# Two attentions and routed experts on eight cores: mask products as steps of their own, routing's intermediates in PSUM, another order of steps

## The chip, the cores and the metric

The kernel runs on the 8 cores of one Trainium2 chip. Each core takes 4 of the 32 sequences of 256 tokens, with 128 channels each, and no core exchanges data with another. The metric is the device time of the slowest core in microseconds. Units are the four sequences of a core.

## The reference

```python
x = L0_attn_x                                   # (32, 256, 128)
x = layernorm(x + attention_A(x))               # 16 heads of 8, rotary embedding, biases, no mask
x = layernorm(x + ffn(x))
# ffn:
x = x + attention_B(layernorm(x, ln1_w))        # 16 heads of 8, causal
logits = xf @ router_w                          # 8 experts, xf = layernorm(x, ln2_w)
rw, sel = top_k(softmax(logits), 2); rw = rw / rw.sum()
h = gelu(einsum('nc,ecf->enf', xf, w1e))        # 256 hidden channels an expert
x = x + sum over the two chosen experts of rw * (h @ w2e)
```

## The kernel before

The whole core's work is written as a list of steps, `ORDER`. A step is a stage, a name, a unit and at times a chunk: stage A is the first attention, B the causal one, M the experts, W the weights and fillers. Each of the engines, and SP's queue of transfers, walks the same list and issues its own part of each step (lines 368 to 960). So moving a step moves it in the in-order queues of all engines that take part in it. What an engine waits for is written out as semaphores.

The steps that matter here:

- `in`: TensorE transposes the tokens, ScalarE copies the high float16 part to SBUF (L531), VectorE writes the low part (L871).
- `qk`, `split`, `pack`: queries and keys in high and low parts. SP's queue brings them into groups of 32 partitions by three transfers (L388); part 0 needs the high parts, parts 1 and 2 the low ones.
- `max`, 8 chunks a unit: TensorE makes scores of two heads (L671) into two banks of PSUM; VectorE reduces them to row maxima (L897 for A, L900 for B). In B, two more products add the causal mask behind the scores (L675). `mt` turns the maxima and SP brings them into the queries' rows.
- `exp`, 8 chunks a unit: transposed scores (L703), ScalarE's exponential (L552), and in B GpSimd's causal select (L464).
- `pv`, `ut`, `ot`, `proj`, `z`: attention output, its turns (L730, L594), the projection, the sum with the residual and its statistics on VectorE (L919 to L828), the power on GpSimd (L470), the normalisation on VectorE (L832).
- `M logits`, `rank`, `tanh`, `route`, `turn`: router logits (6 products of 8 columns), ScalarE's copy (L559), the rank of each expert by comparisons on VectorE (L938 to L944), the share of the first two by a tanh, and the gates in high and low parts (L948 to L950), which TensorE turns (L767).
- `M up`, `gate`, `cut`, `down`: hidden layer in four blocks of 4x128 channels (12 float16 products of 256 columns a block, L589), gelu (L568), times the gate (L957), cut into a high part (L577) and a low part on GpSimd in `CUT_PIECES` pieces (L493), and the product with `w2` (24 of 128 columns, L589). The last block of each unit, and the last two of unit 3, skip the cut and multiply in float32 (L799).
- `W split 3` prepares `w1` and the router on ScalarE (L521, L523) and VectorE (L864, L866), `W split 4` prepares `w2` on GpSimd (L480, L485) and ScalarE (L527). `W load` issues weight transfers on SP, `W vals` clears on GpSimd. `W busy` is 6 products of a constant on TensorE with no reader (L620).
- `M end`: last normalisation and the store.

`places` (L122) gives PSUM's eight banks to the steps in the order of the list, the pair or bank whose last use is the longest ago, and notes for each step which earlier readers TensorE must wait for. `closing` and `opens` describe steps that share a bank over several entries of the list (`pv` in twos, `down` in fours): the bank is open from the first to the last. At L602 TensorE waits for those readers.

## Time and profile before

| | us |
|---|---|
| median of 3 runs | 191.64 |
| lowest, highest | 189.12, 200.24 |
| the profiled execution, its time | 187.59 |
| its span on the slowest core (core 1) | 185.9 |
| spans of the eight cores | 182.8 to 185.9 |

| engine, busy in the span | us | share |
|---|---|---|
| TensorE | 168.6 | 91% |
| VectorE | 152.8 | 82% |
| ScalarE | 113.4 | 61% |
| GpSimd | 97.8 | 53% |

A page of the profile has strips: the span in 40 equal slices (4.65 us here), each digit the busy share in tenths, and in the strip of the clock the granted clock of TensorE in tenths of 2.4 GHz, so that 5 is 1.2 GHz. Views of the trace add busy time by stretch, waits with what ended them, a timeline by engine and the chain of work that ended last. PE is TensorE, DVE VectorE, ACT ScalarE, POOL GpSimd. The span of an execution is a little shorter than its time: the program's start and end lie around it.

### The profile page before, as it was taken

The numbers are of one execution on the slowest core, as the hardware profiler recorded it, in microseconds if no ns is written. First come the engines' busy times: TensorE is split into PE (matmuls) and PEld (weight loads), VectorE is DVE, ScalarE is ACT, GpSimd is POOL, SyncE is SP. The second block draws the span as 40 slices with busy tenths as digits, with TensorE's granted clock in tenths as the row PEclk, the third lists the DMA queues.
The fourth block names the chain that finished last, engine by engine and source line by source line (L and its number), as shares of the span: only waits on it lengthen the run. The fifth ranks groups of instructions, "written<-read, shape, count | busy, mean of one in ns | idle before, by whom it ended". The sixth has DMA issues, their size and how long they took to land.

```text
span 185.9 us, 5010 instructions; the slowest of 8 cores (182.8 to 185.9 us)
## 1 busy us (share of the span) xinstructions
PE 168.6 (91%) x2015; PEld 110.4 (59%) x2015; DVE 152.8 (82%) x303; ACT 113.4 (61%) x178; POOL 97.8 (53%) x158
## 2 busy tenths in 40 slices
PE   8688788898999999999999769989999999999990
PEld 6465344434335465445556334547898988989980
DVE  7899999999479989986979998699899778356463
ACT  3220166678448859689799835798784475666400
POOL 6188980260500320516599593396197756785611
PEclk9999999998559999999999975999999999999998
DMA  5553103047100202005002000000000010000011
GB/s 151 159 164 88 58 2 91 0 105 166 46 5 0 85 5 88 0 20 171 17 0 64 29 0 4 1 4 0 4 0 4 2 30 4 0 4 0 4 42 42
DMA packets 12081, 7.70 MB, mean 41 GB/s; under 512 B 1929, under 2 KB 11914, under 8 KB 12058
## 3 DMA queue, kind: packets, MB, share of 16 engines
q1 hardware_dynamic: 11770, 7.06, 13.5%
q10 hardware_dynamic: 288, 0.33, 0.7%
q8 instruction: 16, 0.26, 0.6%
q14 instruction: 7, 0.06, 0.1%
HBM read 3.65 MB, written 0.52 MB: 22 GB/s over the span
## 4 chain that ended last, share of the span: by engine, by line
PE 62%; DVE 24%; DMA 4%; issue 4%; POOL 2%; SPq 2%; ACT 1%; POOLq 0%; DVEq 0%; ACTq 0%
PE psum L589 20%; DVE mx L897 13%; PE psum L720 13%; PE psum L703 7%; PE psum L675 5%; PE psum L671 5%; PE psum L799 3%; DMA proj_as<-in_proj_a 3%; DVE z L832 2%; PE psum L775 2%; PE psum L594 2%; PE psum L742 2%; PE psum L730 2%; DVE rot L880 2%; DVE w1s L866 2%
## 5 line engine op out<-in xcount | busy, mean ns | idle before, releaser
L552 ACT ACTIVATE pt<-psum 128x1024 f32<-128x1024 f32 (+1 forms) x64 | 57.1, 918 | 19.1 <-PE psum L703 18.9
L897 DVE TENSOR_REDUCE mx<-psum 128x4 bf16<-128x1024 f32 x32 | 37.2, 1220 | 4.4 <-PE psum L671 4.4
L493 POOL TENSOR_TENSOR cuts<-hid,cuts 128x256 f16<-128x256 f32 x44 | 28.3, 676 | 13.1 <-ACT cuts L577 12.9
L720 PE MATMUL psum<-pt,v 128*32 128x256 f32 (+1 forms) x512 | 33.8, 389 | 0.5 <-ACT pt L552 0.5
L900 DVE TENSOR_REDUCE mx<-psum 128x6 bf16<-128x768 f32 x32 | 29.8, 954 | 5.4 <-PE psum L675 5.2
L470 POOL TENSOR_TENSOR rstd<-ve,halfc 128x2 f32<-128x2 f32 (+1 forms) x12 | 9.8, 814 | 39.4 <-DVE ve L924 29.6
L957 DVE TENSOR_TENSOR hid<-hid,psum 128x1024 f32<-128x1024 f32 x16 | 19.2, 1218 | 11.7 <-ACT hid L568 7.3
L671 PE MATMUL psum<-qk 31*128 31x256 f16 (+1 forms) x256 | 23.3, 274 | 4.9 <-DVE mx L900 2.2
L464 POOL TENSOR_SCALAR_AFFINE_SELECT pt<-pt 128x512 f32<-128x512 f32 x32 | 19.8, 636 | 13.6 <-ACT pt L552 13.2
L703 PE MATMUL psum<-qk 32*128 32x256 f16 (+1 forms) x256 | 22.7, 272 | 2.5 <-DVE mx L897 2.4
L568 ACT ACTIVATE hid<-psum 128x1024 f32<-128x1024 f32 x16 | 16.2, 1021 | 11.1 <-PE psum L589 4.9
L589 PE MATMUL psum<-xs,w1s 128*128 128x256 f16 x192 | 22.9, 273 | 0.0
L720 PEld LDWEIGHTS psum<-pt,v 128*32 128x32 f32 x512 | 15.2, 116 | 12.7 <-issue 6.0
L589 PEld LDWEIGHTS psum<-xs,w1s 128*128 128x128 f16 x192 | 18.3, 98 | 2.4 <-issue 0.2
L671 PEld LDWEIGHTS psum<-qk 31*128 31x128 f16 x256 | 7.8, 95 | 15.2 <-issue 3.9
L589 PE MATMUL psum<-w2h,cuts 128*128 128x128 f16 x264 | 16.3, 219 | 0.0
L703 PEld LDWEIGHTS psum<-qk 32*128 32x128 f16 x256 | 7.5, 95 | 14.7 <-issue 7.9
L589 PEld LDWEIGHTS psum<-w2h,cuts 128*128 128x128 f16 x264 | 15.2, 98 | 0.8 <-POOL cuts L493 0.2
L675 PE MATMUL psum<-masks,big 128*128 128x256 f16 x64 | 13.5, 295 | 0.0
L577 ACT ACTIVATE cuts<-hid 128x1024 f16<-128x1024 f32 x11 | 11.5, 1056 | 2.9 <-DVE hid L957 2.9
L450 POOL TENSOR_TENSOR qs<-rot 128x256 f16<-128x256 f32 x7 | 5.1, 748 | 10.2 <-DVE rot L880 10.2
L799 PE MATMUL psum<-w2s,hid 128*128 128x128 f32 x80 | 9.7, 277 | 0.0
(113 smaller groups left out, 250.2 us busy)
## 6 DMA issues: line engine op xcount, KB each, us to landing
qk<-qs SPq DMA_DIRECT2D x24, 128.0 KB, 2.4
hid<-in_w SPq DMA_DIRECT2D x8, 128.0 KB, 2.6
...
```

Of the source, the lines that this page charges most:

```text
L464: pool.affine_select(out=blocks, in_=blocks, pattern=[[0, 2], [0, 2], [1, P]], compare_op=ALU.is_ge, fill=0.0, base=0, channel_multiplier= ...
L493: pool.tensor_tensor(cuts[j % CUT_SLOTS][:, 1, ks, :], hid[(UPS * u + c) % HID_SLOTS][:, ks, :], cuts[j % CUT_SLOTS][:, 0, ks, :], ALU.sub ...
L552: act.activation(pt[pt_at[at] % PT_SLOTS][:, :, 0:n], src, ACT.Exp, scale=SCALE).then_inc(a_free, 1)
L568: act.activation(hid[n % HID_SLOTS][:, :, :], ps[:, :].rearrange("p (c n) -> p c n", c=UPS), ACT.Gelu).then_inc(a_free, 1)
L589: last = pe.matmul(dst, wide(a), moving(b), start=start and n == 0, stop=stop and n == 2)
L671: last = pe.matmul(ps[:, to:to + keys], qk[u][g:g + DATA, q, 0, qt * P:(qt + 1) * P], qk[u][g:g + DATA, q, 1, 0:keys], start=s == "A" or q ...
L675: last = pe.matmul(ps[:, i * BANK + P:i * BANK + 3 * P], big[:, :], masks[:, :].unsqueeze(1).to_broadcast([P, 2, P]), start=False, stop=True)
L703: last = pe.matmul(ps[:, to:to + T - start], qk[u][g:g + GROUP, q, 1, kt * P:(kt + 1) * P], qk[u][g:g + GROUP, q, 0, start:T], start=True, ...
L720: last = pe.matmul(ps[32 * j:32 * j + 32, start:T], v[u][:, kt, 2 * (J * (q // 2) + j) + q % 2, :], probs, start=kt == 0 and q % 2 == 0, s ...
L897: dve.tensor_reduce(mx[u][:, 1:3, heads], ps[:, :].rearrange("p (h t n) -> p t h n", t=TILES, h=2), AX.X, ALU.max).then_inc(d_free, 1)
L900: dve.tensor_reduce(mx[u][:, :, heads], blocks, AX.X, ALU.max).then_inc(d_free, 1)
L957: dve.tensor_tensor(h, h, gs, ALU.mult).then_inc(d_free, 1)
```

## The change

- `B max` is split. A new step `B mask u c` opens the two banks and puts the two mask products there first (they start the accumulation); `B max u c` then adds the scores. The scores of the second query tile are taken in two products of 128 keys instead of one of 256, so that each product meets one mask block or none (6 score products a step for 4). The banks stay open from `mask` to `max`.
- Routing's intermediates go to the bank of the logits, which stays open from `logits` to `route`: the comparisons, half the gate's factor and the gate. The `other` operand and the later uses of the logits are read from PSUM too. `route` writes both parts of the gates from `share` and `half`, without a copy.
- The variance and EPS lie side by side in `mv` (4 memsets at the start, one a unit), and a reduce adds them.
- `CUT_PIECES` goes from 4 to 2: GpSimd's low part is two products of 128x512 instead of four of 128x256.
- `ORDER` is new throughout. `W busy` steps are 10 for 11. Of the moves: `A pack 0` stands ahead of `W load 1` on SP; `W wide 0` is earlier; `B qk 3`, `B max 2 7`, `3 0` and `3 1` come ahead of `W split 3`; `W busy 7`, `8` and `9` stand around and behind it; `B proj 0`, `B z 0` and `M in 0` come behind `B max 3 6`; `M down 3 0` ahead of `M up 3 3`; `M end 2` behind `M down 3 3`.

```diff
-CUT_PIECES = 4
+CUT_PIECES = 2
...
-W split 0 | W busy 0 | W vals 0 | A in 0 | W busy 1 | W split 1 | A qk 0 0 | A qk 0 1 | A in 1 | W load 0 | W bias 0
-A in 2 | W busy 2 | W busy 3 | W split 2 | A qk 1 0 | W wide 0 | A in 3 | A qk 1 1 | A max 0 0 | A max 0 1 | W busy 4
-W load 1 | A max 0 2 | W load 2 | A max 0 3 | W busy 5 | A qk 2 0 | A pack 0 | W load 3 | A v 0 | A pack 1 | A qk 2 1
...
-B ut 0 | B in 3 | B exp 1 4 | B exp 1 5 | B max 2 4 | B ot 0 | B pv 1 0 | B exp 1 6 | B max 2 5 | B exp 1 7 | B proj 0
-B qk 3 | B v 2 | B max 2 6 | B max 2 7 | W split 3 | B z 0 | W busy 10 | B pv 1 1 | B v 3 | B pack 3 | B mt 2 0
-B pv 1 2 | B max 3 0 | W split 4 | B pv 1 3 | B exp 2 0 | B ut 1 | B exp 2 1 | B max 3 1 | B exp 2 2 | B max 3 2
-B exp 2 3 | B max 3 3 | B ot 1 | M in 0 | B exp 2 4 | B max 3 4 | B max 3 5 | B exp 2 5 | B max 3 6 | B mt 3 0
-B pv 2 0 | B exp 2 6 | B max 3 7 | B pv 2 1 | B exp 2 7 | B proj 1 | B mt 3 1 | B exp 3 0 | M rank 0 | M logits 0
...
-M gate 3 2 | M gate 3 3 | M end 1 | M down 2 1 | M down 2 2 | M cut 3 1 | M up 3 2 | M down 2 3 | M up 3 3
-M down 3 0 | M down 3 1 | M end 2 | M down 3 2 | M down 3 3 | M end 3
+W busy 0 | W load 0 | W split 0 | A pack 0 | W vals 0 | A in 0 | W busy 1 | W wide 0 | W split 1 | A qk 0 0 | A qk 0 1
+W busy 2 | A in 1 | W bias 0 | A in 2 | A in 3 | A qk 1 0 | W split 2 | A split 0 | W vals 1 | A split 1 | A qk 1 1
+A v 0 | A max 0 0 | A max 0 1 | A max 0 2 | W busy 3 | A v 1 | W load 1 | W load 2 | W busy 4 | W busy 5 | A max 0 3
...
+B mask 2 5 | B max 2 5 | B pv 0 3 | W load 9 | B mask 2 6 | B exp 1 4 | B max 2 6 | B exp 1 5 | B pv 1 0 | B exp 1 6
+B mask 2 7 | B max 2 7 | B exp 1 7 | B ut 0 | B pack 3 | B mask 3 0 | B max 3 0 | B mask 3 1 | B max 3 1 | W split 3
+W busy 7 | B mt 2 0 | B pv 1 1 | B pv 1 2 | W split 4 | B pv 1 3 | W busy 8 | B v 2 | B mask 3 2 | B max 3 2
+B mask 3 3 | B exp 2 0 | B max 3 3 | W busy 9 | B mask 3 4 | B exp 2 1 | B max 3 4 | B exp 2 2 | B ut 1 | B mt 3 0
+B exp 2 3 | B ot 0 | B mask 3 5 | B max 3 5 | B exp 2 4 | B mask 3 6 | B max 3 6 | B proj 0 | B ot 1 | B exp 2 5
+B pv 2 0 | B mask 3 7 | B max 3 7 | B exp 2 6 | B exp 2 7 | B proj 1 | B pv 2 1 | B v 3 | B mt 3 1 | B exp 3 0
+B exp 3 1 | B z 0 | B pv 2 2 | B pv 2 3 | M in 0 | B exp 3 2 | B ut 2 | B exp 3 3 | B z 1 | M logits 0 | B exp 3 4
...
+M cut 3 1 | M down 2 2 | M up 3 2 | M down 2 3 | M down 3 0 | M up 3 3 | M down 3 1 | M down 3 2 | M down 3 3
+M end 2 | M end 3
...
-    return 2 if step[1] in ("max", "exp", "up") else 1
+    return 2 if step[1] in ("mask", "max", "exp", "up") else 1
 def closing(step):
...
         return (*step[:3], UPS - 1)
+    if step[1] == "mask":
+        return (step[0], "max", *step[2:])
+    if step[1] == "logits":
+        return (step[0], "route", step[2])
     return step
 def opens(step):
-    return step[1] == "pv" and step[3] % 2 == 0 or step[1] == "down" and step[3] == 0
+    return step[1] == "logits" or step[1] == "pv" and step[3] % 2 == 0 or step[1] == "down" and step[3] == 0 or step[1] == "mask"
...
                 for old in before.get(at, ()):
-                    if old in d_at:
+                    if old[1] == "route":
+                        pe.wait_ge(gates_made, old[2] + 1)
+                    elif old in d_at:
                         pe.wait_ge(d_free, d_done(*old))
...
                     last.then_inc(full, 1)
+                if step == "mask":
+
+                    if (u, args[1]) == (0, 0):
+                        pe.wait_ge(loaded["mask"], loads_of["mask"])
+                    banks_read(at)
+                    for i in range(2):
+                        pe.matmul(ps[:, i * BANK + P:i * BANK + 3 * P], big[:, :], masks[:, :].unsqueeze(1).to_broadcast([P, 2, P]),
+                                  start=True, stop=False)
                 if step == "max":
-
                     c = args[1]
...
                     banks_read(at)
-                    if s == "B" and (u, c) == (0, 0):
-                        pe.wait_ge(loaded["mask"], loads_of["mask"])
-
-                    for qt in (1, 0):
+
+                    blocks = ((1, 0, T), (0, 0, T)) if s == "A" else ((1, P, P), (0, 0, P), (1, 0, P))
+                    for qt, key, keys in blocks:
                         for i in range(2):
                             g = GROUP * (2 * pair + i)
-                            keys = T if s == "A" or qt == 1 else P
-                            to = i * BANK + (0 if qt == 1 else T)
-                            last = pe.matmul(ps[:, to:to + keys], qk[u][g:g + DATA, q, 0, qt * P:(qt + 1) * P], qk[u][g:g + DATA, q, 1, 0:keys],
-                                             start=s == "A" or qt == 1, stop=s == "A")
-                    if s == "B":
-                        for i in range(2):
-                            last = pe.matmul(ps[:, i * BANK + P:i * BANK + 3 * P], big[:, :], masks[:, :].unsqueeze(1).to_broadcast([P, 2, P]),
-                                             start=False, stop=True)
+                            to = i * BANK + (key if qt == 1 else T)
+                            last = pe.matmul(ps[:, to:to + keys], qk[u][g:g + DATA, q, 0, qt * P:(qt + 1) * P], qk[u][g:g + DATA, q, 1, key:key + keys],
+                                             start=s == "A", stop=s == "A" or (qt, key) == (1, 0))
                     last.then_inc(full, 1)
...
-                return dve.tensor_scalar(ve[u][:, 0, :], mv[u][:, :, 1], EPS, None, ALU.add)
+                if sequences_done[0] == 1:
+                    dve.wait_ge(eps_set, UNITS)
+                return dve.tensor_reduce(ve[u][:, 0, :], mv[u][:, :, 1:3], AX.X, ALU.add)
             def normalised(dst, src, u, k, tiles=range(TILES)):
...
             for u in range(UNITS):
+                dve.memset(mv[u][:, :, 2:3], EPS).then_inc(eps_set, 1)
                 for w, value in enumerate((0.0, MSCALE)):
...
                     normalised(z, ya if s == "A" else x2, u, 1 if s == "A" else 0).then_inc(z_done[s], 1)
+                if step in ("rank", "route"):
+                    ps = banks(("M", "route", u))
+                    logits = ps[:, 0:TILES * E].rearrange("p (t e) -> p t e", e=E)
+                    four = ps[:, P:2 * P]
+                    half, gate = (ps[:, n * TILES * E:(n + 1) * TILES * E].rearrange("p (t e) -> p t e", e=E) for n in (2, 4))
                 if step == "rank":
...
                     mine = lg[u][:, :, :].unsqueeze(3).to_broadcast([P, TILES, E, E])
-                    others = lg[u][:, :, :].unsqueeze(2).to_broadcast([P, TILES, E, E])
-                    four = ahead[:, :, :].rearrange("p (t e) o -> p t e o", e=E)
-                    link(dve.tensor_tensor(four, others, mine, ALU.subtract))
-                    link(dve.tensor_tensor(four, four, ties[:, :, :].unsqueeze(1).to_broadcast([P, TILES, E, E]), ALU.is_ge))
-                    link(dve.tensor_reduce(rank[u][:, :, :].rearrange("p t e -> p (t e)"), ahead[:, :, :], AX.X, ALU.add))
-                    link(dve.scalar_tensor_tensor(chosen[:, :, :], rank[u][:, :, :], 1.5, lg[u][:, :, :], ALU.is_lt, ALU.mult))
+                    others = logits.unsqueeze(2).to_broadcast([P, TILES, E, E])
+                    by_expert = four.rearrange("p (t e o) -> p t e o", e=E, o=E)
+                    link(dve.tensor_tensor(by_expert, others, mine, ALU.subtract))
+                    link(dve.tensor_tensor(by_expert, by_expert, ties[:, :, :].unsqueeze(1).to_broadcast([P, TILES, E, E]), ALU.is_ge))
+                    link(dve.tensor_reduce(rank[u][:, :, :].rearrange("p t e -> p (t e)"), four.rearrange("p (n o) -> p n o", o=E), AX.X, ALU.add))
+                    link(dve.scalar_tensor_tensor(chosen[:, :, :], rank[u][:, :, :], 1.5, logits, ALU.is_lt, ALU.mult))
                     link(dve.tensor_reduce(total[:, :], chosen[:, :, :], AX.X, ALU.add))
-                    dve.scalar_tensor_tensor(fall[u][:, :, :], wide(total[:, :]), -0.5, lg[u][:, :, :], ALU.mult, ALU.add).then_inc(ranked, 1)
-                    link(dve.tensor_scalar(rank[u][:, :, :], rank[u][:, :, :], 1.5, 0.5, ALU.is_lt, ALU.mult))
+                    dve.scalar_tensor_tensor(fall[u][:, :, :], wide(total[:, :]), -0.5, logits, ALU.mult, ALU.add).then_inc(ranked, 1)
+                    link(dve.tensor_scalar(half, rank[u][:, :, :], 1.5, 0.5, ALU.is_lt, ALU.mult))
                 if step == "route":
                     dve.wait_ge(shared_out, u + 1)
-                    link(dve.scalar_tensor_tensor(gate[u][:, :, :], share[u][:, :, :], 1.0, rank[u][:, :, :], ALU.add, ALU.mult))
-                    link(dve.tensor_copy(gates[u][:, :, 0, :], gate[u][:, :, :]))
-                    dve.tensor_tensor(gates[u][:, :, 1, :], gate[u][:, :, :], gates[u][:, :, 0, :], ALU.subtract).then_inc(gates_made, 1)
+                    dve.scalar_tensor_tensor(gate, share[u][:, :, :], 1.0, half, ALU.add, ALU.mult)
+                    link(dve.scalar_tensor_tensor(gates[u][:, :, 0, :], share[u][:, :, :], 1.0, half, ALU.add, ALU.mult))
+                    dve.tensor_tensor(gates[u][:, :, 1, :], gate, gates[u][:, :, 0, :], ALU.subtract).then_inc(gates_made, 1)
                 if step == "gate":
...
```

## Rows read from the trace of the kernel before

**Rows 1.** Page, strips: VectorE and clock of core 1, clock of core 0.

```profile
DVE  7899999999479989986979998699899778356463
PEclk9999999998559999999999975999999999999998
...
PEclk9999999999999999999999955999999999999999
```

**Rows 2.** Busy by stretch, core 1: PE, PEld, DVE, ACT, POOL, clock, DMA share, GB/s.

```profile
60.00:100.00 40.00, 39.84 (x542) 22.00 (x542) 35.15 (x78) 32.09 (x56) 18.71 (x27) 1.00 0.15 45
100.00:118.00 18.00, 15.09 (x180) 7.56 (x178) 15.88 (x20) 11.49 (x18) 11.31 (x16) 0.81 0.08 24
128.00:180.00 52.00, 52.00 (x610) 46.69 (x608) 37.41 (x93) 31.09 (x42) 33.11 (x51) 1.00 0.03 7
```

**Rows 3.** Chain that ended last, 95 to 128 us: start, us, what.

```profile
102.41 2.83 DVE w1s L866 x2
105.25 2.21 DVE z L832 x2
107.46 0.88 DVE mx L900
```

**Rows 4.** Waits of PE, 98 to 128 us: us in total, times, longest.

```profile
PE psum L671 <- DVE mx L900: 2.2, 1, 2.2
PE psum L594 <- DVE z L832: 0.4, 1, 0.4
PE psum L671 <- DMA qk<-qs: 0.4, 1, 0.4
PE psum L730 <- ACT utB L557: 0.3, 1, 0.3
PE psum L594 <- DVE o L909: 0.2, 1, 0.2
```

**Rows 5.** Chain again, behind the starved stretch.

```profile
112.50 0.32 PE psum L671 x4
112.82 0.54 PE psum L675 x2
```

**Rows 6.** Timeline of PE: start, us to the modelled end, what.

```profile
98.99 0.39 PE L675 MATMUL psum<-masks,big 128*128 128x256 f16 x2
99.31 0.34 PE L671 MATMUL psum<-qk 31*128 31x256 f16 x4
99.58 0.39 PE L675 MATMUL psum<-masks,big 128*128 128x256 f16 x2
99.81 0.83 PE L620 MATMUL psum<-const-bfloat16-1.0 128*128 128x256 bf16 x6
100.57 0.86 PE L720 MATMUL psum<-pt,v 128*32 128x256 f32 x16
```

**Rows 7.** Spans of cores and their mean granted clock.

```profile
core 0: 183.2 us, clock 0.972
core 1: 185.9 us, clock 0.951
```

**Rows 8.** Timeline of GpSimd beside `B z 0`.

```profile
105.01 4.59 POOL L485 TENSOR_TENSOR w2h<-w2s,w2h 128x512 f16<-128x512 f32 x4 [2.03 <-ACT w2h L527]
```

**Rows 9.** Single lines: count, duration ns minimum/median/maximum, first and last start.

```profile
L832 DVE TENSOR_SCALAR z<-o,mv,rstd x8: 341/493/1192, 105.2 to 144.1; 128x128 f32<-128x128 f32 x8
L949 DVE CAST gates<-gate x4: 175/370/596, 125.9 to 154.0; 128x16 f16<-128x16 f32 x4
L919 DVE TENSOR_TENSOR o<-psum,x x8: 273/281/292, 97.8 to 141.2; 128x128 f32<-128x128 f32 x8
L493 POOL TENSOR_TENSOR cuts<-hid,cuts x44: 663/670/797, 134.1 to 174.4; 128x256 f16<-128x256 f32 x44
L425 POOL MEMSET halfc<- x1: 102/102/102, 1.8 to 1.8; 128x4 f32 x1
```

**Rows 10.** Timeline of VectorE at the end.

```profile
183.00 0.60 DVE L832 TENSOR_SCALAR z<-ya,mv,rstd 128x128 f32<-128x128 f32 x2 [0.81 <-POOL rstd L470]
```

77 lines of the change are left out of this document (41 added, 36 removed).

## The prediction

> **What bounds the kernel now.** I read the strips of the page first, for where VectorE is full and where TensorE's clock is down [rows 1]; then the busy time by stretch, the waits and the chain. Three stretches show. Up to about 45 us VectorE is full with the score blocks of the first attention. From 60 to 100 us TensorE is the full engine (39.84 of 40 us), and from 128 to 180 us wholly (52.00 of 52) [rows 2]. Between them, from 100 to 118 us, it is busy for 15.09 of 18 us at a mean clock of 0.81 [rows 2]. That is the hole of this kernel. Since TensorE has no slack behind it, a microsecond saved there arrives at the end, and one saved on VectorE, ScalarE or GpSimd behind 128 us does not.
>
> The chain of waits says what makes the hole [rows 3]. It runs down VectorE: the two large products of `W split 3` (2.83 us), then `B z 0` with 2.21 us, and only then the reduce of `B max 3 0`, which frees the bank pair for which TensorE waits. TensorE's waits in this stretch give the price: 2.2 us for the reduce, 0.4 for a transfer and 0.3 for `utB`, 2.9 us together [rows 4]. Right behind them the clock strip shows 5, half of 2.4 GHz [rows 1]. A scores-and-mask step then takes 0.32 + 0.54 = 0.86 us [rows 5], against 0.59 us before (98.99 to 99.58) [rows 6].
>
> **The change, part by part.** *Order around `W split 3`.* `B z 0` and `M in 0` move behind `B max 3 7`, `B qk 3` and `B max 2 7` move ahead, and `B max 3 0` and `3 1` now stand before `W split 3`. While VectorE spends its 2.8 us on the split, TensorE's queue holds three busy groups (0.76 us each, 99.81 to 100.57) [rows 6], three `pv` steps and `v 2`, some 5 us of work that needs nothing from it. The wait on `mt 3 0`, `exp 2 0` and the queue behind `max 3 2` is covered by that work; without it the split would show whole, 2.8 us. I take the 2.9 us of waits as gone. Two more busy groups stand on a path that is TensorE's own: 2 x 0.76 = +1.5 us. The group removed near the start lies in the stretch where VectorE is full, and is worth nothing.
>
> *The clock.* A mean of 0.81 over 18 us, with half speed as the lower level, is 18 x 0.19 / 0.5 = 6.8 us at half speed [rows 2]. At 0.59 against 0.86 us for equal work that costs 6.8 x (1 - 0.59/0.86) = 2.1 us. The fall came right behind the starved stretch, so with it filled I count 2.1 us as gained. From below this is 0, if the clock falls all the same. Another core gives a second price: core 1 has a further half-clock stretch near 50 us that core 0 has not [rows 1], and it is 2.7 us longer [rows 7].
>
> *Mask products ahead of the scores.* The columns are the same (768 of scores, 512 of mask in a step), the scores now in six products of 128 instead of two of 256 and two of 128. So 64 products more in 32 steps. Two mask products of 256 columns took 0.23 us (99.58 to 99.81) [rows 6], so one of 128 is 0.058 us; if nothing of the added ones overlapped that is 64 x 0.058 = +3.7 us. But two scores products run side by side: 768 columns took 0.27 us (99.31 to 99.58), which is 384 at 2.4 GHz (0.16) and 0.11 more. With the same columns I am near the lower end, 0, and take +0.35 us. The other side: a mask pair followed by scores takes 0.32 us (98.99 to 99.31), followed by other full-array work 0.23 us [rows 6]. So each change between the kinds of product (full array, 32 rows, 32 columns) costs about 0.1 us. Counted in the two orders, the changes fall from 104 to 98 in the second attention: -0.6 us. Those saved earlier are under VectorE.
>
> A mask step holds two of the eight banks from its own place to the scores' reduce. In the new order 13 of 32 stand directly ahead of their scores, the others one to three steps ahead, 27 steps in sum. I price the holding at 0; its upper bound is the fourth rival.
>
> *Routing in PSUM.* This is about VectorE beside GpSimd. `B z 0` took its 2.21 us just while GpSimd's products of 128x512 ran [rows 3, 8]; the same instruction has a minimum of 341 ns and a maximum of 1192, and the copy of 16 gate values 175 to 596 [rows 9]. An operation that reads a PSUM operand and an SBUF one is steady: 273 to 292 ns for 128x128 [rows 9]. The copy's median is 370 ns, so an instruction may lose 0.2 us; ten of them in each of four units free up to 8 us of VectorE, nearly all beneath a full TensorE. On the path they count only where TensorE waits for VectorE at the start of the experts: 0.4 us for `z` and 0.2 for `o` [rows 4]. I take 0.4 us of that, the ends being 0 and 0.6. The first output of routing now needs no copy and one wait less, inside the same term. The logits' bank is held from `logits` to `route`; its next user waits for `gates_made`, and that user stands behind `turn` anyway: 0.
>
> [...] The skill's VectorE: DVE Perf Modes, section on the TRN2 errata, speaks against the change: it gives 120 cycles of fixed cost to an operation from PSUM and 58 to one from SBUF. By that, ten operations of the first unit would add an estimated 0.65 us to the path, and the sum would be 0.65 us higher; the steady 273 to 292 ns do not show it [rows 9].
>
> *GpSimd's low parts in two pieces.* Four pieces of 128x256 take 4 x 0.67 = 2.68 us, two of 128x512 take 2 x 1.15 = 2.30 us [rows 8, 9]. The first comes 0.48 us later, the last 0.38 us earlier. TensorE is full from 128 to 180 us and waits for neither: 0. Without that cover a late first piece costs 11 x 0.48 = 5.3 us, but it stands several steps ahead of its `down`.
>
> *Small ones.* Four memsets of `mv` come ahead of VectorE's opening. GpSimd's memset of 128x4 is 0.10 us [rows 9], so +0.4 us from above; the chain of the first pack runs over GpSimd, which is later, and I take +0.2 us. The reduce in place of the add reads four values instead of two: 0. `A pack 0` is issued ahead of five loads on SP; part 1 waits for GpSimd's parts anyhow: 0. `M end 2` moves behind the last statistics, where VectorE waits 0.81 us for GpSimd's power [rows 10] and two normalisations (0.60 us together, same row) fit: 0, or +0.6 if they do not. Then unit 2's store goes out with the last one.
>
> **Sum.** -2.9 + 1.5 - 2.1 + 0.35 - 0.6 - 0.4 + 0.2 = -3.95 us. The profiled execution took 187.59 us (span 185.9 and 1.7 around it), so 183.6 us, a ratio of 0.979. The median shown, 191.64, lies 4.05 us above that execution. At the same distance the changed kernel has 191.64 - 3.95 = 187.7 us.
>
> **The rivals.**
> 1. *Forecast*: hole and clock fall gone, 187.7 us, own range 184.5 to 190. Chance 0.47.
> 2. *More*: the slowest core also loses its stretch near 50 us, another 2.7 us [rows 1, 7]: 185.0 us. For it: core 0 has none there. Against: nothing in the change aims there. 0.13.
> 3. *The hole only moves*, and the change does not do what it says. `B proj 0`, `z 0` and `M in 0` now pile up behind `B max 3 7`, with routing of two units behind them on VectorE. If the clock falls there after all, the 2.1 us stay, and of the other 3.95 - 2.1 = 1.85 us half is eaten: 190.7 us. For it: both cores shown have their fall in this part [rows 1]. 0.22.
> 4. *Slower: held banks.* Each mask step stops TensorE's in-order queue until a pair is free, and a pair is freed by a reduce of 0.88 us or more [rows 3]. VectorE is busy 35.15 of 40 us in that stretch [rows 2]. The wait must be (3.95 + 3.8)/32 = 0.24 us a step to make the kernel slower by 2%; at 0.35 us it adds 11.2 us: 198.9 us. For it: 27 steps of holding. Against: the order leaves fewer bank uses within four steps of their release (44 against 66). 0.15.
> 5. *PSUM dearer.* If routing's operations on PSUM cost 0.06 us more each and the chain of the first unit bears it, ten of them add 0.6 us: 188.3 us. Against: the steady operations from PSUM [rows 9]. The page on VectorE named above is the rule behind it. 0.03.
>
> **Numbers.** The prediction is 187.7 us. About 2% (3.8 us) is what a measurement of this kernel can tell from no change. The forecast sits on that line: of its 0.47 I give 0.32 to faster, since both ends of the clock's price and the VectorE time freed lean that way. With rival 2 that is 0.45 faster; 0.15 + 0.22 + 0.03 = 0.40 the same; 0.15 slower. The range runs from 183.0 (rival 2, and a median as near the profile as the lowest run, 189.12) to 193.0 us, which holds cases 1, 2, 3, 5 and the mild part of 4.
>
> **What would show it.** In the changed kernel's TensorE timeline between `W busy 7` and `W busy 9` no wait over 0.5 us, and a clock strip without a half-speed stretch near 108 us: right. A scores step of six products at 0.27 us or less to the next start: right; 0.37 or more: the 3.7 us bound. Routing's operations each within 30 ns of one value: right. Waits of TensorE for VectorE's reduce ahead of the mask's line, over 0.24 us a step, would show rival 4. A clock fall behind `B proj 1` would show rival 3. The prediction is wrong at once if the first reduce comes later than 14.8 us by over 1 us, or if TensorE is not full from 128 us on.

## The result: 181.94 us where 187.7 was forecast

| | before | after |
|---|---|---|
| median, us | 191.16 (4 runs, 189.12 to 200.24) | 181.94 (4 runs, 181.47 to 185.78) |
| ratio of the times, 95% interval | | 0.957 [0.947, 0.967] |
| the same, taken again on another chip | 188.43 (13 runs) | 182.18 (4 runs), 0.964 [0.957, 0.971] |
| the profiled execution | 187.59 | 182.08 |
| its slowest core | 185.9 | 180.4 |

The prediction was 187.7 us with a range of 183.0 to 193.0: the time lies 1.1 us below the range. The ratios leave out executions in which the cores of one die ran longer at a lower clock than the others, as in the 200.24 and the 185.78 us here, and the profiles of `b_mask_in_step` and `a_z1_early` below are of such executions, so that only their stretches at full clock are compared.

The page of the changed kernel, core 2, which is the slowest; the strips are of VectorE and of TensorE's clock (4.51 us a slice):

```profile
DVE  7889999997999999769986998598739549593264
...
PEclk9978978996999999969999999999999999999998
...
L674 PE MATMUL psum<-masks,big 128*128 128x256 f16 x64 | 12.3, 285 | 0.2
```

The hole is filled. Busy by stretch of the same core, beside [rows 2]:

```profile
60.00:100.00 40.00, 38.27 (x562) 21.20 (x557) 34.03 (x72) 29.50 (x49) 18.91 (x27) 0.96 0.17 46
100.00:118.00 18.00, 17.82 (x280) 11.37 (x282) 15.19 (x35) 15.56 (x29) 15.48 (x22) 1.00 0.01 3
```

```profile
120.00:170.00 50.00, 50.00 (x606) 43.96 (x596) 33.32 (x91) 32.89 (x46) 31.34 (x32) 1.00 0.03 7
```

TensorE works 17.82 of 18 us from 100 to 118 us, where it had 15.09, at full clock where it had 0.81. Of the 17.82 us, 2.3 are the three busy groups, whose products nobody reads; there was one such group (0.76 us) before. Its timeline there, beside [rows 6]: L674 are the mask products, L689 the scores, L717 the scores of the exponential, L633 a busy group, L734 `pv`.

```profile
98.99 0.34 PE L689 MATMUL psum<-qk 31*128 31x128 f16 x6
99.26 0.39 PE L674 MATMUL psum<-masks,big 128*128 128x256 f16 x2
99.86 0.84 PE L633 MATMUL psum<-const-bfloat16-1.0 128*128 128x256 bf16 x6
...
104.71 0.28 PE L717 MATMUL psum<-qk 32*128 32x256 f16 x2
104.73 0.28 PE L689 MATMUL psum<-qk 31*128 31x128 f16 x4
104.83 0.22 PE L717 MATMUL psum<-qk 32*128 32x128 f16 x2
104.85 0.22 PE L689 MATMUL psum<-qk 31*128 31x128 f16 x2
105.00 0.84 PE L633 MATMUL psum<-const-bfloat16-1.0 128*128 128x256 bf16 x6
```

TensorE waits for nothing while VectorE prepares `w1`; six score products take 0.27 us (98.99 to 99.26), as the four did. Where an exp step stands ahead of the scores, both run side by side in 0.29 us (104.71 to 105.00).

The spans of the cores say what is left, beside [rows 7]. The cores do the same work, and where the clock stays up all the time the span is 175.6 us:

```profile
core 2: 180.4 us, clock 0.958
...
core 4: 175.6 us, clock 0.998
```

**Where the time went.** All further readings go by five stretches of each core, cut at instructions of the trace: *a* from the start of the first reduce of attention A to the first of B, *b* from there to the end of B's 24th reduce, *c* to the end of the 32nd, *d* to the first product of the experts with `w1`, *e* to TensorE's last product. The table has the median over the eight cores, for *a* and *c* also the lowest and highest.

```
kernel            a                   b     c                   d     e
before            47.1 (45.8 to 50.3) 36.4  17.2 (16.8 to 17.9)  9.4  53.1
after             45.3 (43.9 to 46.7) 36.3  14.0                 9.3  53.0
after_again       46.2 (43.9 to 49.2) 35.9  14.0                 9.3  53.0
a_parts_old       45.2 (43.9 to 46.6) 36.3  14.0                10.2  55.0
b_parts_new       47.9 (46.6 to 51.0) 36.8  17.1 (16.6 to 17.7)  9.4  62.1
b_split_moved     47.3 (45.8 to 49.4) 36.4  15.7 (14.8 to 16.7)  9.4  53.1
b_z0_later        47.7 (46.2 to 49.4) 36.4  16.6 (15.7 to 16.7)  9.7  53.1
a_no_busy         44.5 (43.9 to 46.7) 36.4  14.3 (13.8 to 17.1)  9.3  53.0
a_z1_early        46.9 (45.9 to 48.2) 35.9  14.0                 9.3  53.0
b_z1_later        48.5 (46.5 to 50.6) 37.1  18.0                 9.4  53.1
b_mask_in_step    47.4 (45.8 to 50.8) 38.6  18.4                 9.9  53.1
a_mask_at_scores  43.9 (43.9 to 46.3) 39.2  14.3                 9.3  53.0
a_mask_behind     44.1 (44.0 to 46.7) 38.6  14.0                 9.4  53.0
a_route_sbuf      46.0 (44.1 to 46.8) 35.8  14.0                10.2  55.6
b_route_psum      46.7 (45.8 to 49.3) 36.4  17.7 (16.8 to 18.1)  9.5  61.9
a_cut4            46.1 (43.9 to 46.7) 36.3  14.0                 9.3  53.2
b_cut2            47.4 (47.0 to 50.3) 36.4  18.0 (16.8 to 18.1)  9.4  55.4
a_busy_more       46.3 (46.3 to 47.7) 36.3  14.0                 9.3  53.0
a_busy_mid        45.5 (44.4 to 46.9) 36.0  14.0                 9.3  53.0
b_busy_less       48.8 (47.9 to 51.4) 36.4  17.9 (16.8 to 18.0)  9.4  53.1
```

The gain lies in two places: 3.2 us in *c*, which the prediction had, and 1.9 us in *a* (45.8 to 43.9, the lowest of each kernel, on cores with a whole clock), which it had at nothing.

The slowest cores of the two profiled executions (spans 185.9 and 180.4) differ by 5.5 us: -4.1 in *a*, +1.4 in *b*, -2.8 in *c*, and the rest is 0.2 us or less each. Of the 4.1 us, 1.9 are the change's; the other 2.2, and the 1.4 in *b*, follow from where the clock fell on these two cores (10.2 us at half speed in *a* before; 6.8 us in *a* and 3.4 in *b* after), which differs between cores of one execution.

### The profile page after: what moved, and what is told of

It is laid out like the page before. It is cut to its first block, busy times and chain, and to the rows that moved or that the text cites. A ratio compares the mean times of both kernels' runs of the same rounds, so it can differ in the third digit from the quotient of the medians.

```text
span 180.4 us, 5097 instructions; the slowest of 8 cores (175.6 to 180.4 us)
## 1 busy us (share of the span) xinstructions
PE 165.7 (92%) x2073; PEld 110.4 (61%) x2073; DVE 144.4 (80%) x307; ACT 112.3 (62%) x178; POOL 94.8 (53%) x136
## 4 chain that ended last, share of the span: by engine, by line
PE 65%; DVE 19%; ACT 5%; issue 5%; DMA 2%; POOL 2%; POOLq 0%; SPq 0%; DVEq 0%
PE psum L600 24%; PE psum L734 13%; DVE mx L914 10%; PE psum L689 5%; PE psum L674 4%; PE psum L717 4%; ACT pt L563 3%; PE psum L813 3%; PE psum L605 3%; DMA qk<-qs 2%; PE psum L789 2%; PE psum L756 2%; DVE qk L858 2%; DVE rot L897 2%; PE psum L633 1%
## 5 line engine op out<-in xcount | busy, mean ns | idle before, releaser
L734 PE MATMUL psum<-pt,v 128*32 128x256 f32 (+1 forms) x512 | 32.2, 376 | 0.4 <-ACT pt L563 0.2
L504 POOL TENSOR_TENSOR cuts<-hid,cuts 128x512 f16<-128x512 f32 x22 | 24.9, 1161 | 14.2 <-ACT cuts L588 14.2
L689 PE MATMUL psum<-qk 31*128 31x128 f16 (+1 forms) x320 | 22.5, 249 | 2.5 <-DMA qk<-qs 1.1
L717 PE MATMUL psum<-qk 32*128 32x256 f16 (+1 forms) x256 | 21.4, 263 | 1.7 <-DVE mx L914 0.8
L734 PEld LDWEIGHTS psum<-pt,v 128*32 128x32 f32 x512 | 14.8, 113 | 11.7 <-issue 3.8
L689 PEld LDWEIGHTS psum<-qk 31*128 31x128 f16 x320 | 9.1, 94 | 13.9 <-issue 8.5
L717 PEld LDWEIGHTS psum<-qk 32*128 32x128 f16 x256 | 7.0, 93 | 10.5 <-issue 2.8
L674 PE MATMUL psum<-masks,big 128*128 128x256 f16 x64 | 12.3, 285 | 0.2
L600 PE MATMUL psum<-xs,wa 128*128 128x256 f16 x48 | 7.9, 320 | 2.7 <-DVE xs L888 1.8
```

Source lines behind the costliest of these rows:

```text
L504: pool.tensor_tensor(cuts[j % CUT_SLOTS][:, 1, ks, :], hid[(UPS * u + c) % HID_SLOTS][:, ks, :], cuts[j % CUT_SLOTS][:, 0, ks, :], ALU.sub ...
L600: last = pe.matmul(dst, wide(a), moving(b), start=start and n == 0, stop=stop and n == 2)
L674: pe.matmul(ps[:, i * BANK + P:i * BANK + 3 * P], big[:, :], masks[:, :].unsqueeze(1).to_broadcast([P, 2, P]), start=True, stop=False)
L689: last = pe.matmul(ps[:, to:to + keys], qk[u][g:g + DATA, q, 0, qt * P:(qt + 1) * P], qk[u][g:g + DATA, q, 1, key:key + keys], start=s == ...
L717: last = pe.matmul(ps[:, to:to + T - start], qk[u][g:g + GROUP, q, 1, kt * P:(kt + 1) * P], qk[u][g:g + GROUP, q, 0, start:T], start=True, ...
L734: last = pe.matmul(ps[32 * j:32 * j + 32, start:T], v[u][:, kt, 2 * (J * (q // 2) + j) + q % 2, :], probs, start=kt == 0 and q % 2 == 0, s ...
```

## The experiments

Names that begin with a_ are variants of the changed kernel, names with b_ of the kernel before. Every ratio is to the kernel before on the same chip.

**Parts or order.** `a_parts_old` has the new order and the mask steps, with routing, `CUT_PIECES` and the variance as before; `b_parts_new` the reverse.

> The changed kernel with its new order and its mask steps, but routing's intermediates back in SBUF, EPS added by a tensor_scalar again and GpSimd's low parts in four pieces. Theory 1 (the order is what pays, the three other parts work under a full TensorE): 0.0 to 0.5 us slower than the changed kernel, and the stretch from the last B reduce to the first product of the experts (9.3 us in the changed kernel) at most 0.5 us longer. Theory 2 (VectorE's operations freed from GpSimd's port are the part of the gain that was not foreseen): at least 2 us slower, 1.5 us of it in that stretch.

> The kernel before with its own order and its masks behind the scores, and only the three small parts new: routing in PSUM, EPS by a reduce, two pieces. Theory 1: within 1 us of the kernel before, TensorE's wait of 2.2 us ahead of the score step of B max 3 1 stays. Theory 2: 2 us or more faster than the kernel before.

Measured: 183.91 us, 0.975 [0.969, 0.980], and 197.86 us, 1.047 [1.041, 1.054]. The order with its mask steps has the gain in *a* and *c*; without the parts *d* is 0.9 and *e* 2.0 us longer, which is the second theory in size, with more of it in *e* than it had. The parts alone make the old order 9.0 us worse in *e*, which neither theory had. TensorE's waits of `b_parts_new`, core 1, from 118 us on (us in total, times, longest):

```profile
PE psum L598 <- DVE hid L976: 5.1, 3, 2.4
PE psum L778 <- ACT hid L577: 1.2, 2, 0.9
```

TensorE waits for gated blocks of the hidden layer, and for gelu: it is not full in *e* in this combination. On this core the clock stays up in *e*, which takes 59.7 us, 6.6 more than before, about the sum of the waits. Five of the others have two falls of 3.4 us each there and 62.1 us, so some 2.4 of the 9.0 us are the clock's.

**Routing and the pieces, each alone.** `a_route_sbuf` puts routing's intermediates back in SBUF and closes the logits' bank; `b_route_psum` does the change's routing in the old order. The other pair is one line:

```diff
 # a_cut4
-CUT_PIECES = 2
+CUT_PIECES = 4
 # b_cut2
-CUT_PIECES = 4
+CUT_PIECES = 2
```

> The changed kernel with routing's intermediates in SBUF again and the logits' bank free after ScalarE's copy, nothing else. Theory F (VectorE's routing instructions wait for GpSimd and delay the gates): the 2.0 us behind the first expert product and 0.9 ahead of it come back here. Theory E: at most 0.5 us.

> The kernel before with routing's intermediates in the logits' bank, nothing else. Theory H (banks): most of the 9 us in the experts' stretch (53.1 to 62.1) are here, and TensorE waits for the gate's reader. Theory G: within 1 us of the kernel before.

> The changed kernel with GpSimd's low parts in four pieces again, nothing else. Removing all three small parts had cost 2.0 us behind the first product of the experts (53.0 to 55.0) and 0.9 ahead of it. Theory E (the pieces are what the new order leans on, as ScalarE's gelu waits for the last one): the 2.0 us come back here. Theory F (routing is): here at most 0.3 us.

> The kernel before with two pieces instead of four, nothing else. All three small parts on the old order had made the experts' stretch 62.1 us instead of 53.1. Theory G (the first low part comes 0.48 us later in each of 11 blocks, and the old order has no room for it): 3 to 6 us slower. Theory H (the logits' bank, open from logits to route, starves the experts of banks): within 0.5 us of the kernel before.

Measured: `a_route_sbuf` 184.97 us, 0.981 [0.977, 0.985]; `b_route_psum` 198.69 us, 1.056 [1.049, 1.062]; `a_cut4` 181.58 us, 0.964 [0.960, 0.968]; `b_cut2` 191.65 us, 1.015 [1.009, 1.020]. The writes of the gates (ns minimum/median/maximum), first of the changed kernel, core 2:

```profile
L971 DVE SCALAR_TENSOR_TENSOR gates<-share,psum x4: 160/162/164, 120.8 to 153.6; 128x16 f16<-128x16 f32 x4
L972 DVE TENSOR_TENSOR gates<-psum,gates x4: 174/174/175, 121.0 to 153.8; 128x16 f16<-128x16 f32 x4
```

and of `a_route_sbuf`, core 2:

```profile
L966 DVE CAST gates<-gate x4: 174/175/1082, 118.7 to 154.9; 128x16 f16<-128x16 f32 x4
L967 DVE TENSOR_TENSOR gates<-gate,gates x4: 174/628/1166, 118.9 to 155.1; 128x16 f16<-128x16 f32 x4
```

From PSUM each keeps within 5 ns; from SBUF the same write took up to 1166 ns. In *d* this shows directly. On core 4 of `a_route_sbuf` the routing instructions of unit 0 take 2.9 us, where core 4 of the changed kernel has 1.7, and the low part of unit 1's tokens stands behind them in VectorE's queue. TensorE waits for it:

```profile
PE psum L600 <- DVE xs L888: 0.8, 1, 0.8
```

TensorE's waits behind 118 us, `a_route_sbuf`, core 2:

```profile
PE psum L600 <- DVE hid L974: 1.8, 1, 1.8
PE psum L781 <- DVE gates L967: 0.5, 1, 0.5
```

Together it costs 0.9 us in *d* and 2.6 in *e*, so that routing, and not the pieces, is what the new order leans on. The 2.6 are not the slow writes alone: the edit also changes which banks the later steps get. The wait of 1.8 us is at `M up 0 3`, for which `places` now names the reader `M gate 0 2`, and in the changed kernel `B pv 3 3` and `M route 1`. No run separates the two. In the old order the same routing costs 8.8 us in *e*; the waits of `b_route_psum`, core 3, behind 118 us:

```profile
PE psum L597 <- DVE hid L972: 4.6, 3, 2.4
PE psum L777 <- ACT hid L576: 1.7, 2, 1.4
```

Here the giving out of the banks is what delays TensorE. The bank from `logits` to `route` is held for 11 to 13 steps in the old order and for 6 to 11 in the new one, and all later banks shift with it. The three waits of 4.6 us are at `M up 0 3`, `1 0` and `2 3`. In the kernel before, the last readers of their banks that `places` names are `up 0 2`, `gate 0 2` and `gate 2 1`, 11, 6 and 8 steps ahead; in `b_route_psum` they are `gate 0 2`, `gate 0 3` and `gate 2 2`, 4, 4 and 7 steps ahead. Each core also has one or two falls of 3.4 us in *e*, which are part of the 8.8 us.

In the new order four pieces make *e* 0.2 us longer than two. In the old order two make it 2.3 us longer than four, less than the 3 to 6 that were expected. TensorE waits once in `b_cut2`, at `M up 1 1` and not at a `down`; core 1:

```profile
137.44 1.13 DVE L939 TENSOR_TENSOR ahead<-ahead,ties 128x128 f32<-128x128 f32 x1
```

```profile
PE psum L589 <- DVE hid L957: 1.9, 1, 1.9
```

It waits for `gate 0 3`, which stands in VectorE's queue behind unit 2's routing instructions, on operands in SBUF. Beside GpSimd's products of 128x512 the comparison of L939 takes up to 1132 ns, and beside those of 128x256 up to 643 ns (kernel before, core 0). The new order shows the same: with routing in SBUF *e* is 55.6 us with two pieces (`a_route_sbuf`) and 55.0 with four (`a_parts_old`). With routing in PSUM the coarser pieces cost nothing.

**Masks.** `b_mask_in_step` and `a_mask_at_scores` issue the mask products first and directly ahead of the six score products; `a_mask_behind` takes the old form (four score products, masks last) in the new order. The edit of the second, for the mask step's own products:

```diff
 if step == "mask":
     banks_read(at)
-    for i in range(2): pe.matmul(... big, masks, start=True, stop=False)
 if step == "max":
     banks_read(at)
+    if s == "B":
+        for i in range(2): pe.matmul(... big, masks, start=True, stop=False)
     blocks = ...
```

> The kernel before with its own order; only inside each B max step the two mask products are issued first and then six score products of 128 keys. Theory 1 (the recorded price: 0 to 3.7 us more for the added products, 0.35 taken): 0 to 1 us slower than the kernel before, as the number of changes between full products and products of 32 rows stays nearly the same. Theory 3 (scores that end a step run side by side with the transposed scores of the next exp step, as these use the other row groups): 1 to 3 us faster, and the score products of a step start within 0.3 us of the exp's in the timeline.

> The changed kernel with the banks opened at the same places, but the two mask products issued directly ahead of the scores and not at the mask step. Theory 1: 0.3 us slower at most. Theory 3 (masks out of the way let scores run beside exp products): 1 us or more slower, and of it all between the first and the last B reduce (50.4 us in the changed kernel's median core).

> The changed kernel with the banks opened at the same places, but the scores as before: four products, and the two mask products behind them in the same step. Theory 1 (recorded: ahead or behind costs the same but for 0.35 us of added products and 0.6 us of changes of kind): the 24 B reduces take 36.3 to 37.5 us. Theory 3 (masks out of the way pay by themselves, not only against masks directly ahead): 38.5 us or more, as with the masks directly ahead of the scores (39.2).

Measured: 194.83 us, 1.029 [1.020, 1.037]; 185.51 us, 0.982 [0.976, 0.987]; 184.58 us, 0.982 [0.971, 0.993]. In *b* they take 38.6, 39.2 and 38.6 us, where before and after take 36.4 and 36.3. So masks first within the step cost 2.2 us in the old order (0.09 us a step), where one theory had a microsecond at most for the whole kernel and the other a gain; behind *b* more is lost, for which no cause was found. In the new order the mask steps bring 2.9 us against masks directly ahead of the scores, and 2.3 us against the old form. The old form takes 36.4 us in the old order and 38.6 in the new one, with the banks opened early in the latter. Why it is dearer there is open: the order and the holding of the banks changed together.

TensorE's timeline shows a mechanism for masks directly ahead of the scores. `b_mask_in_step`, core 7:

```profile
90.59 0.34 PE L703 MATMUL psum<-qk 32*128 32x256 f16 x4
90.86 0.39 PE L668 MATMUL psum<-masks,big 128*128 128x256 f16 x2
91.18 0.34 PE L675 MATMUL psum<-qk 31*128 31x128 f16 x6
91.36 0.33 PE L703 MATMUL psum<-qk 32*128 32x256 f16 x4
```

Here exp, masks and scores come one after the other: 0.27 + 0.32 us until the scores begin, and only the tail of the scores overlaps. In the changed kernel exp and scores (104.71 above) take 0.29 us together. A mask step ahead of the exp step keeps the two small kinds of product neighbours. It does not explain `a_mask_behind`, where exp products and scores are neighbours too.

**The hole.** `b_z0_later` moves only `B z 0` out of VectorE's queue behind the split. `b_split_moved` moves the split itself:

```diff
-B qk 3 | B v 2 | B max 2 6 | B max 2 7 | W split 3 | B z 0 | W busy 10 | B pv 1 1 | B v 3 | B pack 3 | B mt 2 0
-B pv 1 2 | B max 3 0 | W split 4 | B pv 1 3 | B exp 2 0 | B ut 1 | B exp 2 1 | B max 3 1 | B exp 2 2 | B max 3 2
+B qk 3 | B v 2 | B pack 3 | B max 2 6 | B max 2 7 | B z 0 | W busy 10 | B pv 1 1 | B v 3 | B mt 2 0
+B max 3 0 | B max 3 1 | W split 3 | B pv 1 2 | B pv 1 3 | W split 4 | B exp 2 0 | B ut 1 | B exp 2 1 | B exp 2 2 | B max 3 2
```

`a_no_busy` is the changed kernel without `W busy 7`, `8` and `9`.

> The kernel before with one step moved: B z 0 behind B max 3 3 in the order, away from GpSimd's products on w2. Theory A (the normalisation held up by GpSimd makes the hole): VectorE's B z 0 takes 0.7 us instead of 2.2, TensorE's wait of 2.2 us falls to 0.7 us or less, and the clock fall behind it goes or shortens: 2 to 5 us faster. Theory D (the 2.9 us of W split 3 on VectorE makes the hole, z only stands behind it): 1.6 us faster at most and the clock still falls for 6.8 us or more.

> The kernel before with nothing but its local order changed: the pack of unit 3 ahead of B max 2 6, B max 3 0 and B max 3 1 ahead of W split 3, and the pv steps 1 2 and 1 3 behind it. Theory (the hole of 2.9 us comes from VectorE's queue holding the split ahead of a reduce for which TensorE waits): TensorE's longest wait between 100 and 112 us falls below 1 us, the stretch from the 24th to the 32nd reduce of the second attention goes from 17.2 us to 14 to 15, with no half-speed stretch at 104 to 110 us, and the time falls by 3 to 5 us: ratio 0.975 to 0.985. Rival (the rest of the queue is as full): the wait comes back at the next reduce or at the transfer of the pack, the clock falls as before, 17 us stay, ratio 0.99 to 1.00.

> The changed kernel without W busy 7, 8 and 9 (18 products that nothing reads). Theory A (they stand on TensorE's own path, as recorded, 0.76 us each): 2.3 us faster between the 24th and the last B reduce (14.0 us in the changed kernel), if the clock stays up. Theory B (they hold the clock over VectorE's split): the clock falls behind the split and that stretch is as long as before or longer, up to +2 us.

Measured: 187.69 us, 0.994 [0.989, 0.999]; 188.36 us, 0.998 [0.993, 1.003]; 182.84 us, 0.972 [0.964, 0.980]. Moving `z 0` alone leaves the wait, under another name: in `b_z0_later` TensorE stands 2.5 us for `z 0`, now ahead of `M in 0`. In `b_split_moved`, core 4, 96 to 125 us, no wait for VectorE's reduce is left, and others took its place, 3.5 us in all for 2.9 before:

```profile
PE psum L671 <- ACT pt L552: 1.6, 1, 1.6
PE psum L671 <- DMA qk<-qs: 0.9, 1, 0.9
PE psum L720 <- ACT mt L545: 0.8, 1, 0.8
```

Yet on the four cores whose clock now stays up *c* is 14.8 to 15.0 us; on the four with a fall of 6.8 us it is 16.3 to 16.7. So a fall of 6.8 us costs some 1.7 us here. What the edit won in *c*, 1.5 us in the median, is this and no shorter wait. The time did not move with it: the slowest core still had the fall, and *a* and the start before it, whose order is unchanged, were 0.2 and 0.6 us longer in the median. Whether that is so in all its executions was not profiled.

`a_no_busy` tells what the three groups do. Without them TensorE waits 2.0 us in *c* on every core with a whole clock (1.7 to 2.0 on the others); core 3, 95 to 112 us:

```profile
PE psum L717 <- ACT utB L568: 1.2, 1, 1.2
PE psum L744 <- DVE mx L917: 0.3, 1, 0.3
```

So the reordering by itself leaves 2.0 of the 2.9 us, under other names, and the groups stand in them. Busy by stretch of two of its cores, first core 3:

```profile
98.00:102.00 4.00, 2.77 (x52) 1.59 (x41) 4.00 (x5) 3.48 (x8) 1.97 (x3) 1.00 0.01 2
102.00:106.00 4.00, 3.19 (x47) 1.75 (x46) 3.56 (x7) 3.77 (x7) 4.00 (x5) 1.00 0.03 5
106.00:110.00 4.00, 4.00 (x67) 2.56 (x62) 3.77 (x12) 2.73 (x5) 4.00 (x8) 1.00 0.00 0
```

then core 1:

```profile
98.00:102.00 4.00, 2.78 (x59) 1.82 (x49) 4.00 (x5) 3.51 (x7) 1.97 (x4) 1.00 0.01 2
102.00:106.00 4.00, 3.19 (x37) 1.67 (x40) 3.36 (x6) 3.73 (x6) 4.00 (x5) 0.85 0.01 4
106.00:110.00 4.00, 4.00 (x36) 2.25 (x34) 3.17 (x9) 1.78 (x3) 3.08 (x7) 0.50 0.00 1
```

TensorE is busy for the same 2.8 and 3.19 us of 4 us, and then the clock of one falls to its lower level (0.50, 1.2 GHz) and that of the other doesn't. Where it stays, *c* is 13.8 us: the three groups, 2.3 us of work, lie on the path with 0.2 us of it, since TensorE would have waited. Where it falls, *c* is 14.9 to 17.1, as the theory of a held clock had it: 1.1 us more for a fall of 3.4 us, 2.8 for one of 6.8. With the groups no core fell in *c*, in either profile of the changed kernel.

**Where the 1.9 us of *a* are.** In *a* VectorE has no idle time on the two cores shown. Its instructions in that stretch, by line (mean ns); kernel before, core 7:

```profile
L880 DVE SCALAR_TENSOR_TENSOR rot<-psum,bcol,ropes 128x256 f32<-128x256 f32 x9 | 3.9, 481 | 0.0
L832 DVE TENSOR_SCALAR z<-ya,mv,rstd 128x128 f32<-128x128 f32 x4 | 1.3, 378 | 0.0
L919 DVE TENSOR_TENSOR ya<-psum,xin 128x128 f32<-128x128 f32 x4 | 1.0, 282 | 0.0
```

changed kernel, core 4:

```profile
L897 DVE SCALAR_TENSOR_TENSOR rot<-psum,bcol,ropes 128x256 f32<-128x256 f32 x8 | 3.5, 477 | 0.0
L848 DVE TENSOR_SCALAR z<-ya,mv,rstd 128x128 f32<-128x128 f32 x2 | 0.7, 396 | 0.0
L936 DVE TENSOR_TENSOR ya<-psum,xin 128x128 f32<-128x128 f32 x2 | 0.5, 288 | 0.0
```

One `z` step fewer: `A z 1` stood behind `A max 3 7`, and now stands behind `B max 0 2`, where TensorE is the full engine. `a_z1_early` puts it back:

```diff
-... A exp 2 5 | A max 3 6
-B pack 0 | A pv 2 1 | A max 3 7 | A exp 2 6 | B v 0 | B mask 0 0 | B max 0 0 | A proj 1 | ... | A pv 2 3 | A z 1
+... A exp 2 5 | A max 3 6 | A proj 1
+B pack 0 | A pv 2 1 | A max 3 7 | A z 1 | A exp 2 6 | B v 0 | B mask 0 0 | B max 0 0 | ... | A pv 2 3
```

`b_z1_later` moves `z 1` in the old order behind `B max 0 1`, with `B in 1` and `B qk 1` behind it.

> The changed kernel with A proj 1 and A z 1 put back where the order before has them: z 1 behind A max 3 7, ahead of the first max step of the second attention. VectorE has no idle time in the first attention, and one z step is some 2 us of its instructions there (two sums of 0.28, two statistics of 0.28, two aggregates of 0.17, two small ones of 0.16 and two normalisations of 0.35 to 0.4 us). Theory (the kernel before lost 1.9 us to that place of z 1, which the prediction did not count): from the first reduce of the first attention to the first of the second 45.7 to 46.0 us on cores without a fall of the clock, for 43.9, at most 0.5 us given back in the 24 reduces behind it (36.3), and the time 1.5 to 2 us longer: ratio to the kernel before about 0.975. Rival (VectorE's work only trades places, since it is 90% busy behind it as well): 45.8 us and then 34.5, the same time, ratio 0.964.

> The kernel before with A z 1 moved behind B max 0 1, B in 1 behind B max 0 2 and B qk 1 behind B max 0 3. Theory: the first stretch falls from 45.8 to 43.9 us on cores without a fall, the next stays at 36.4 to 37, the time falls 1.5 us: ratio about 0.99. Rival (in this order the 24 reduces take the 1.9 us back, because TensorE waits for the later reduces or for B in 1): 43.9 and then 38.3, ratio 1.00.

Measured: 183.60 us, 0.976 [0.968, 0.983], and 190.66 us, 1.007 [1.002, 1.012]. In the changed kernel *a* is 45.9 us on the four cores with a whole clock, 2.0 more. *b* has 35.9 us, as in `after_again`, so at most 0.4 us come back. A timeline of VectorE, `a_z1_early`, core 4, has the price: 1.26 us ahead of the reduce at 58.57 and 0.57 behind it.

```profile
57.31 0.48 DVE L936 TENSOR_TENSOR ya<-psum,xin 128x128 f32<-128x128 f32 x2
57.70 0.47 DVE L837 BATCH_NORM_STATS2 stats<-ya 128x6 f32<-128x128 f32 x2
58.10 0.30 DVE L840 BATCH_NORM_AGGREGATE mv<-stats 128x2 f32<-128x6 f32 x2
58.43 0.16 DVE L844 TENSOR_REDUCE ve<-mv 128x2 f32<-128x4 f32 x1
58.51 0.16 DVE L941 TENSOR_SCALAR ve<-mv 128x2 f32<-128x2 f32 x1
58.57 1.22 DVE L914 TENSOR_REDUCE mx<-psum 128x4 bf16<-128x1024 f32 x1
59.83 0.66 DVE L848 TENSOR_SCALAR z<-ya,mv,rstd 128x128 f32<-128x128 f32 x2
```

In the old order the move doesn't work: VectorE now waits 1.5 us for scores (TensorE waits for the pack's transfer), *a* keeps 46.5 us at best and *b* grows by 0.7 us: neither the theory nor its rival had that.

**Busy groups and the early falls.** `a_busy_more` has two more groups (behind `A max 0 7` and `A max 1 0`), `a_busy_mid` one (behind `A exp 1 3`, near 40 us), `b_busy_less` lacks `W busy 8` and `9` of the kernel before. `after_again` is the changed kernel beside them.

> The changed kernel with two more busy groups in the first attention (behind A max 0 7 and behind A max 1 0), where the kernel before had two of its own. Theory A (recorded: VectorE is full there, a busy group is worth nothing): no difference, the stretch from the first A reduce to the 24th B reduce stays at 80.1 us on cores without a clock fall. Theory C (TensorE's work counts from the first reduce on, because VectorE's lead is spent later): 1.5 us longer there.

> The changed kernel once more, beside three variants on one chip. Expected: ratio to the kernel before 0.95 to 0.965; on cores without a fall of the clock near 42 us, 43.9 us from the first reduce of the first attention to the first of the second, 36.3 to the 24th, 14.0 to the 32nd.

> The changed kernel with one more busy group, between the exp step 1 3 and the max step 2 4 of the first attention (near 40 us), where TensorE waits 0.36 to 0.56 us several times for VectorE's reduces and, on some cores, its clock falls right behind. Theory (the fall follows these waits): no core falls near 42 us, every core takes 43.9 to 44.5 us from the first reduce to the first of the second attention, and the slowest core gains up to 2 us: ratio to the changed kernel about 0.99. Rival (work of TensorE before a fall doesn't matter, or the group lies on the path): the same falls on as many cores, and up to 0.8 us more: ratio 1.00 to 1.01.

> The kernel before without its busy groups 8 and 9 (at the first reduces of unit 1, near 24 to 28 us), two fewer of 0.76 us each. Theory A (there VectorE is full, a group costs nothing): the stretch from the first reduce of the first attention to the first of the second stays at 45.8 us on cores without a fall, unless the clock falls more often. Theory B (TensorE shares the path there, as the changed kernel with two more groups hints): 0.5 to 1.5 us less, ratio 0.992 to 0.997.

Measured: 183.00 us, 0.973 [0.966, 0.979]; 182.18 us, 0.964 [0.957, 0.971]; 181.42 us, 0.965 [0.961, 0.969]; 190.89 us, 1.012 [1.002, 1.022]. Without its two groups every core of `b_busy_less` falls for 6.8 us near 26 us, and *a* grows by 1.7 us in the median. Core 4 of it:

```profile
20.00:30.00 10.00, 7.41 (x77) 3.98 (x75) 9.62 (x12) 4.26 (x7) 7.69 (x15) 0.84 0.09 28
```

and of the kernel before:

```profile
20.00:30.00 10.00, 8.80 (x95) 4.99 (x93) 9.68 (x12) 4.72 (x8) 7.50 (x15) 1.00 0.09 28
```

More groups are no remedy by themselves: with two more near 25 us seven cores fell near 42 us and the eighth near 24 us, and *a* was 46.3 us. With one near 40 us none fell there, four cores kept 44.4 us (0.5 for the group), and the other four fell near 24 us. The times are the same as the changed kernel's within the intervals.

## Why the prediction was wrong

The miss is 187.7 - 181.94 = 5.8 us. It has two parts, 1.5 us of the sum (183.6 against 182.08 for the profiled execution) and 4.2 us of the step from there to the median.

1. **"At the same distance the changed kernel has 191.64 - 3.95"**: this step failed, and is the larger part. The median of before lay 4.05 us above its profiled execution, that of after 0.14 us below. Three runs that reach 200.24 fix no offset: with 13 runs each the median of before was 188.03, 188.43 and 189.17 on other chips. The profiled execution was the better base, and the ratio 0.979 worked out from it stood beside the other number.
2. **"Those saved earlier are under VectorE"**: with such words the prediction put TensorE's work in *a* at nothing, and the sum has no term for VectorE's own. It saw that VectorE is full up to 45 us and did not ask which of VectorE's instructions leave the full stretch. `A z 1` did: 2.0 us, shown by `a_z1_early`. That the sum is off by no more than 1.5 us is in part luck, since on the slowest cores *a* moved by 4.1 us and *b* by 1.4, against terms of nothing and -0.25.
3. **Hole -2.9, clock -2.1, groups +1.5**, together -3.5 us: *c* lost 2.8 us on the core from which the rows came (16.8 to 14.0) and 3.2 in the median. The sum is near, its terms are not. "I take the 2.9 us of waits as gone" is wrong by 2.0 us, which are still there without the groups, and the groups cost 0.2 us for 1.5, since they stand in these waits (`a_no_busy`). The two errors nearly cancel. A fall of 6.8 us, 2.1 forecast, is 1.7 in `b_split_moved` and 2.8 in `a_no_busy`. The prediction also counts one group removed early. It is three: ten stood ahead of the hole before, seven do now. Nor is a group early in attention A worth nothing where it keeps the clock up: without two of them *a* grew by 1.7 us in the old order (`b_busy_less`).
4. **Score products +0.35, fewer changes of kind -0.6**: *b* moved by -0.1 us in the median, but not because these terms are small. In the new order the mask steps are worth 2.3 us against the old form (`a_mask_behind`), and that form is 2.2 us dearer in the new order than in the old. The sum had neither, and they cancel. The added products cost nothing (0.27 us a step as before), and the same products as one step with the masks cost 2.2 us.
5. **Bank of the logits, 0**: right in the new order only. In the old one this change costs 8.8 us. There its later banks are last read by a gate product four steps ahead. Likewise the pieces: 0 forecast, 0.2 us better measured, but 2.3 us worse in the old order. The prediction looked for the danger at the `down` ("it stands several steps ahead of its `down`"). The old order meets that condition as well, with 11 to 17 steps in all blocks but the last, and the wait came at an `up`, through routing on SBUF operands.
6. **Routing in PSUM, -0.4**: before to after *d* moved by 0.2 us. Within the new order the edit is worth 3.5 us, 0.9 in *d*, where VectorE's slow routing instructions can be seen on the path, and 2.6 in *e*, together with other banks. The direction came from the right rows; the size from a stretch of the old order. The writes held their times within 5 ns, as forecast. The Trainium skill, SBUF - State Buffer, section Who interferes with whom, says that a VectorE instruction with two SBUF inputs contends with a GpSimd instruction that reads SBUF, that copies, casts and `tensor_scalar` can contend with a single one in the modes that use both port pairs, and that outside these modes one SBUF input does not contend. The trace agrees, though it does not show the mode: up to 1166 ns with two SBUF inputs, up to 1082 for the cast with one, 160 to 175 with one in PSUM and one in SBUF. In [rows 9], too, both instructions that spread have a single SBUF tensor besides their scalars, so the number of SBUF inputs alone does not tell them apart: the cast (175 to 596 ns) and the `tensor_scalar` (341 to 1192).
7. **PSUM dearer** did not come: 160 to 164 ns for a gate write with one PSUM input, 174 at the least for the copy from SBUF. The Trainium skill, VectorE: DVE Perf Modes, section on the TRN2 errata, gives 120 cycles of fixed cost from PSUM for 58 from SBUF, from which the prediction estimated 0.65 us for ten operations. In these durations it does not appear: the second write takes 174 ns with one input in PSUM and 174 at the least with both in SBUF.
8. **Opening +0.2**: the memsets took 0.06 us each, and the first reduce came at 14.9 us in the median of the cores, for 15.3.
9. **The rivals.** Held banks (0.15): no; TensorE sat idle 0.2 us ahead of all 64 mask products. The hole moving (0.22): no, neither the clock nor the time shows it, though 2.0 us of waits are left beneath the groups. The early fall going too (0.13): partly. The slowest core of before had one of 10.2 us in *a* (50.3 us), that of after two of 3.4 us (46.3 us, 2.4 above a whole clock); but four cores had a fall in *a* before and four after, so the change did not remove them.
